# Moving the start-up loads to one queue, and reordering one job's weight work on ScalarE and VectorE

## What was changed

The loads that ACT's queue issued at the start (two weight pairs, five small vectors, two tensors of bias bits) are issued by SP's queue instead, behind x and c of tile 0 and ahead of x of tile 1 and the turn of k; the small ones now stand ahead of the weight pairs. In ACT's job the output copy comes before the high copy of the previous unit. In DVE's job the maxima and reciprocals come first, then the sum of this job's own unit (it was the next job's unit, at the end of the job, with unit 0 ahead of the loop), then the low copy of the previous unit, then the low halves.

```diff
--- before.py
+++ after.py
@@ -281,6 +281,14 @@
 
             load_x(0)
             load_c(0)
+            for at, src in ((0, exps), (4, bexps), (8, mask_weight), (12, scale), (13, biasscale)):
+                n = src.shape[0]
+                sp.dma_start(small[:, at:at + n], src.rearrange("(a n) -> a n", a=1).to_broadcast([P, n])
+                             ).then_inc(small_in, 16)
+            for k, src in enumerate((pbias, nbias)):
+                sp.dma_start(bits[:, k, :], src.rearrange("(p j) n -> p (j n)", p=P)).then_inc(small_in, 16)
+            load_w(0)
+            load_w(1)
             load_x(1)
             turn_k(0)
             load_c(1)
@@ -492,15 +500,6 @@
                     last = nc.scalar.activation(half, half, ACT.Tanh, scale=0.5)
                 last.then_inc(th_ready, 1)
 
-            for w in range(2):
-                nc.scalar.dma_start(pairs[w][0], pw_t[w // NWCH, w % NWCH]).then_inc(w_in[w], 16)
-                nc.scalar.dma_start(pairs[w][1], nw_t[w // NWCH, w % NWCH]).then_inc(w_in[w], 16)
-            for at, src in ((0, exps), (4, bexps), (8, mask_weight), (12, scale), (13, biasscale)):
-                n = src.shape[0]
-                nc.scalar.dma_start(small[:, at:at + n], src.rearrange("(a n) -> a n", a=1).to_broadcast([P, n])
-                                    ).then_inc(small_in, 16)
-            for k, src in enumerate((pbias, nbias)):
-                nc.scalar.dma_start(bits[:, k, :], src.rearrange("(p j) n -> p (j n)", p=P)).then_inc(small_in, 16)
             c_split(0)
             act.wait_ge(small_in, 16 * 7)
             nc.scalar.activation(coef, small[:, 8:12], ACT.Tanh, scale=0.5).then_inc(coef_tanh, 1)
@@ -516,10 +515,10 @@
                            oacc[:, :, :]).then_inc(bias_out, 1)
             for j in JOBS:
                 t, s = j.t, j.q
+                if j.n > 1 and JOBS[j.n - 2].closes_group:
+                    output(JOBS[j.n - 2].group)
                 if 0 <= j.n - 1 < UNITS:
                     weights_high(j.n - 1)
-                if j.n > 1 and JOBS[j.n - 2].closes_group:
-                    output(JOBS[j.n - 2].group)
                 high_parts(j)
                 if j.n + 1 < UNITS:
                     chunk_tanh(2 * j.n + 2)
@@ -655,21 +654,20 @@
                     ins.then_inc(bias_step, 1)
             maxima(JOBS[0])
             maxima(JOBS[1])
-            weights_sum(0)
             dve.wait_ge(bias_summed, 1)
             nc.vector.tensor_copy(bias_row[:, :].rearrange("p (q j) -> p j q", j=8)[:, 4:8, :],
                                   ffnb.rearrange("p (j q) -> p j q", j=4)).then_inc(bias_out, 1)
             for j in JOBS:
                 t, s = j.t, j.q
-                if 0 <= j.n - 1 < UNITS:
-                    weights_low(j.n - 1)
                 if j.n + 2 < len(JOBS):
                     maxima(JOBS[j.n + 2])
                 if j.n > 1 and JOBS[j.n - 2].closes_group:
                     reciprocals(JOBS[j.n - 2].group)
+                if j.n < UNITS:
+                    weights_sum(j.n)
+                if 0 <= j.n - 1 < UNITS:
+                    weights_low(j.n - 1)
                 low_parts(j)
-                if j.n + 1 < UNITS:
-                    weights_sum(j.n + 1)
                 for k in y_at(t, s, 2):
                     y_split(k)
                 if s == C_LO[steps(t)] and t + 2 < TILES:
```

## The computation

```python
def reference(x, ctx, pweight, nweight, exps, bexps, mask_weight, scale, pbias, nbias, biasscale):
    # 16 heads of 64, causal; softmax over keys in float32
    x = x + attention(query=layernorm(x), key=ctx, value=ctx)
    soft = sigmoid(pweight) - sigmoid(nweight)
    weight = einsum('oin,n->oi', soft, exps * sigmoid(mask_weight)) * scale[0]
    bias_raw = einsum('on,n->o', pbias - nbias, bexps)
    bias = round(abs(clip(bias_raw, -1, 1)) * 15) / 15 * sign(bias_raw) * biasscale[0]
    return x + einsum('bsi,oi->bso', layernorm(x), weight) + bias
```

## The kernel as it stood

| | us |
|---|---|
| median of 3 runs | 1276.34 |
| lowest, highest | 1272.81, 1276.34 |
| the profiled execution: time | 1276.34 |
| the profiled execution: span | 1274.5 |
| PE busy in the span | 1167.0 (92%) |
| DVE busy | 1033.5 (81%) |
| ACT busy | 928.2 (73%) |
| POOL busy | 597.3 (47%) |
| granted TensorE clock, mean | 0.980 |

### Its profile

One profiled execution on the slowest core, in us unless ns is written; L12 is line 12 of the kernel. 1 busy time (PEld: TensorE's weight loads), 2 busy tenths in 40 slices (PEclk: granted clock), 3 DMA queues, 4 the chain that ended last, 5 costly groups with the idle time before them and its releaser, 6 DMA issues.

```text
span 1274.5 us, 29189 instructions
## 1 busy us (share of the span) xinstructions
PE 1167.0 (92%) x11376; PEld 882.4 (69%) x11376; DVE 1033.5 (81%) x1593; ACT 928.2 (73%) x2019; POOL 597.3 (47%) x717
## 2 busy tenths in 40 slices
PE   0767788999999999999999999999999999999998
PEld 0666676677776777777776777777776677777753
DVE  4576679889897888888988888888988888888861
ACT  2788777787777777777787777777777777777730
POOL 3499864433325854334137744333239653422241
PEclk9788799999999999999999999999999999999999
DMA  8988845333326854434326854333238753230013
GB/s 222 322 235 295 297 132 113 93 80 82 83 51 148 169 132 103 115 67 101 67 68 153 179 117 117 72 97 84 70 81 175 165 125 84 68 67 18 18 50 83
DMA packets 228984, 152.92 MB, mean 120 GB/s; under 512 B 204272, under 2 KB 204272, under 8 KB 228848
## 3 DMA queue, kind: packets, MB, share of 16 engines
q1 hardware_dynamic: 227264, 148.92, 47.2%
q10 hardware_dynamic: 1584, 2.14, 0.5%
HBM read 67.15 MB, written 16.78 MB: 66 GB/s over the span
## 4 chain that ended last, share of the span: by engine, by line
PE 63%; DVE 16%; issue 5%; POOL 5%; ACT 5%; DMA 3%; SPq 2%; ACTq 0%; POOLq 0%; DVEq 0%
PE ffnb L391 19%; PE ptb L359 14%; PE oacc L373 7%; PE slot L346 7%; PE slot L347 7%; DVE pt_lo L553 5%; PE oacc L375 4%; DVE stats L567 3%; POOL v L750 2%; ACT pt_hi L453 2%; DVE mx L546 2%; PE slot L391 2%; PE slot L350 1%; DVE ring L602 1%; ACT osb L460 1%
## 5 line engine op out<-in xcount | busy, mean ns | idle before, releaser
L553 DVE SCALAR_TENSOR_TENSOR pt_lo<-ptb,pt_hi 128x384 f16<-128x384 f32 (+2 forms) x688 | 382.7, 597 | 117.1 <-ACT pt_hi L453 114.9
L453 ACT ACTIVATE pt_hi<-ptb 128x384 f16<-128x384 f32 (+2 forms) x688 | 326.3, 527 | 161.0 <-PE ptb L359 159.9
L443 ACT ACTIVATE p<-slot,mx 128x512 f32<-128x512 f32 (+7 forms) x512 | 378.0, 747 | 52.4 <-DVE mx L546 50.3
L391 PE MATMUL ffnb<-wt,yt 128*128 128x512 f16 x1440 | 366.5, 380 | 18.2 <-DVE ring L602 17.6
L546 DVE TENSOR_REDUCE mx<-slot 128x1 f32<-128x640 f32 (+7 forms) x352 | 359.3, 1021 | 21.2 <-PE slot L350 18.5
L359 PE MATMUL ptb<-id,p 128*128 128x128 f32 x2304 | 323.4, 279 | 12.3 <-DVE pt_lo L553 11.3
L346 PE MATMUL slot<-kt,qt 128*128 128x128 f16 (+3 forms) x1056 | 269.7, 285 | 33.0 <-DMA qs<-qt 27.8
L735 POOL TENSOR_TENSOR att<-osb 128x256 f32<-128x256 f32 x128 | 99.6, 778 | 421.9 <-ACT osb L460 401.3
L347 PE MATMUL slot<-kt,qs 128*128 128x128 f16 (+3 forms) x1056 | 269.6, 285 | 0.0
L359 PEld LDWEIGHTS ptb<-id,p 128*128 128x128 f32 x2304 | 245.7, 141 | 20.2 <-issue 17.3
L373 PE MATMUL oacc<-v,pt_hi 128*128 128x128 f16 x2304 | 244.2, 221 | 3.5 <-DVE pt_lo L553 1.9
(11 more groups left out here) (77 smaller groups left out, 1070.7 us busy)
## 6 DMA issues: line engine op xcount, KB each, us to landing
ring<-in_x_dram SPq DMA_DIRECT2D x32, 512.0 KB, 4.9
cin<-in_ctx_dram SPq DMA_DIRECT2D x32, 512.0 KB, 4.0
qs<-qt SPq DMA_DIRECT2D x64, 256.0 KB, 3.8
out_dram<-ring SPq DMA_DIRECT2D x32, 512.0 KB, 2.9
v<-in_L_ffn_pweight_dram SPq DMA_DIRECT2D x20, 512.0 KB, 7.3
kt<-in_L_ffn_nweight_dram SPq DMA_DIRECT2D x15, 512.0 KB, 8.2
kt<-in_L_ffn_pweight_dram SPq DMA_DIRECT2D x5, 512.0 KB, 5.4
ring<-in_L_ffn_pweight_dram SPq DMA_DIRECT2D x5, 512.0 KB, 5.4
```

Source lines behind the costliest of these rows:

```text
L391: last = pe.matmul(dst, yt[:, k % 2, a * KT_N + kk, :], wt[:, c, kk, half * 512:half * 512 + 512], start=r == 0, stop=r == 3 * KT_N - 1)
L443: last = nc.scalar.activation(p32[:, j.par, hh * j.keys:(hh + 1) * j.keys], slot[:, j.par, base:base + j.keys], ACT.Exp, bias=mx[:, j.par, ...
L453: nc.scalar.activation(pt_hi[:, j.par, P * blocks.start:P * blocks.stop], ptb[:, c % 2, 0:P * len(blocks)], ACT.Copy, scale=P_SCALE).then_ ...
L553: nc.vector.scalar_tensor_tensor(pt_lo[:, j.par, cols], ptb[:, c % 2, 0:P * len(blocks)], P_SCALE, pt_hi[:, j.par, cols], ALU.mult, ALU.su ...
```

## Expected

No engine is full in the first 180 us; behind them PE is the bound. The sum -2 + 2.5 + 15 x 0.4, less some 2 us, gives about +4 us: 1280 us, from 1268 to 1291.

## On the chip

Run time went up by 1.2%.

The changed kernel takes 1290.09 us (median of 4 runs, 1289.13 to 1292.59) against 1275.59 us for the kernel before (median of 4, 1272.81 to 1276.34): the ratio is 1.012, with a 95% interval from 1.0099 to 1.0143. That is a loss of 1.2%, clear of the noise. The profiled execution took 1291.95 us with a span of 1290.2 us, 15.7 us more than the span before.

A forecast was written before the change was run, and what follows sets the result against it.

The forecast's parts named there:

- The ring: Each weight unit, PE and VectorE: scores, maxima, sum, low part, PE's turn, next scores; 9.8 us with semaphores against 9.4.
- The gain that was set aside: VectorE's maxima, no longer held by POOL (44.7 us waits), shorten units by 0.4 us; with earlier loads 1265 us; faster 0.27.
- the units' term: The 15 weight units in the first 180 us: each 0.4 us longer, 15 x 0.4, less some 2 us.
- ACT's splits: In the weight units, ScalarE's splits were said to hide some 2 us of the added time.
- Product and sum: VectorE's weight sum in each unit, priced at 2.7 us.
- The start: Loads before the first scores (27.8 us): small ones ahead of weight pairs, k and q turns behind; only 2 us gained.
- the first unit's sum: On VectorE, the first unit's sum falls behind the maxima of job 2: 2.5 us later.
- ScalarE's order: ACT's output (0.60 us) ahead of its high copy delays that copy about 1.5 us, hidden by the sum on DVE.
- What is lost early reaches the end: Behind the first 180 us PE is the bound, so their gain or loss reaches the end unchanged.

## Looking back

### Why the prediction was right in direction and cause, and short in size

The feed-forward weight is made in 16 units, one in each of the first 16 jobs. The main cause of the loss (1290.09 us against 1275.59): on VectorE (DVE), the sum that PE's next weight unit needs was put behind the maxima, which need PE's scores, which PE makes only behind its turn of the previous unit (the matmuls that transpose and sum it). VectorE's low copy, which writes the low half of the weight, frees the PSUM bank for the next turn and was put behind the maxima too. That closes a ring between PE and VectorE, and a unit takes 10.29 us instead of 9.39. With VectorE's new order alone the kernel took 1288.52 us against 1273.27 (ratio 1.0107); with the sum and the low copy in front of the maxima and all else of the change kept, it took 1272.61 us against 1274.68 (ratio 0.9983).

- **The ring was named ahead, and is there.** The prediction said that scores, maxima, sum, low part and PE's turn follow each other in a ring of 9.8 us, longer than the 9.4 us that a unit took. One round measured 9.88 us, and the mean of 14 was 10.30 us. The trace shows it in a pair of waits: the maxima waited 56.9 us for PE's scores at 15 jobs, and PE waited 50.0 us for the low copy at 15 units.
- **The gain that was set aside did not come, as said.** VectorE had waited 44.7 us for POOL. The change removes nearly all of that wait, and the time gets longer: a wait was removed that had slack, and one was put in that has none.
- **The step that failed is the size of the units' term.** The prediction put it at 15 x 0.4 us, less 2 us where ACT's splits (its casts of the normalized x and of ctx to float16) hide the ring. Measured are 10.29 us a unit instead of 9.39, so 15 x 0.90 = 13.5 us. Two things were wrong in it. First, the scores were priced at 0.8 us, a short form. Over the 14 rounds from 48.92 to 193.07 us the terms of the chain, each with the gap behind it, have these means: turn 4.41 us (predicted 4.3; one round holds a stall of 1.60), scores 1.40 (0.8), maxima and reciprocals 1.14 (1.0), product and sum 2.68 (2.7), low copy 0.66 (0.65). The prediction had 0.35 us more for semaphores, while the gaps of the round of 9.88 us add up to 0.10, so in that round the missing scores and the surplus for semaphores nearly cancel: that 9.8 came so close to it is in part luck. Second, 2 us were deducted for ACT, which has no link in these 14 rounds; the 9.4 us of before are a mean over all units and hold the splits already.
- **Product and sum were priced rightly, as a mean.** The product took 1.20 us at 88.28 us, with POOL's subtraction ending at 88.31, and 2.75 us at 107.83, beside a subtraction of POOL from 107.15 to 109.50.
- **The clock makes the ring longer.** In the four windows below (of the changed kernel) PE turns a unit, makes scores, waits mostly idle for VectorE, and turns the next unit. The third number from the end is the granted clock.

```profile
171.90:176.31 4.41, 4.41 (x19) 4.29 (x20) 0.88 (x2) 3.33 (x7) 3.86 (x4) 0.50 1.12 302
176.31:178.24 1.93, 1.93 (x9) 0.89 (x8) 0.00 (x0) 0.58 (x1) 1.93 (x2) 0.51 0.97 209
178.24:182.53 4.29, 1.23 (x19) 0.99 (x17) 4.23 (x5) 3.29 (x6) 1.37 (x2) 0.89 0.00 0
182.53:186.93 4.40, 4.40 (x19) 4.28 (x20) 2.99 (x3) 2.69 (x6) 3.54 (x2) 0.50 0.04 8
```

  In the stretch in which PE was busy for 1.23 of 4.29 us the mean grant was 0.89; in the next it was 0.50, the lower level, 1.2 GHz. Over all units the mean grant is 0.79, where it was 0.83. A 512-wide score matmul takes 0.43 us in the chain at the lower level, a 384-wide one 0.32 us around 105.6 us (grant 0.50) and 0.16 us around 96.5 us (1.00). The Trainium skill, page "TensorE: Matmul & The Clock Gate", says in its Part 1 that an idle array is given 1.2 GHz and a busy one 2.4 GHz, and that back-to-back matmuls at the lower one start every N / 1.2 ns; the trace agrees: the grant is at the lower level behind the mostly idle stretch, and 512 / 1.2 = 427 ns, an estimate by that page, stands against the 0.43 us of the chain. From first to last start, the scores of 14 jobs (all with 256 and 384 keys a row and the first two with 512) took 1.31 us a job on average, and 1.11 us in the kernel before, which ran some of them at the lower level too. That is about 3 us of the 13.5 us, an estimate from these two means (14 x 0.20). No run isolates the clock's share.
- **The start was too kindly judged, and mattered little.** The prediction gave the first scores 2 us for the small loads, now issued first, and charged 2.5 us for the first unit's sum. The first scores came 0.65 us earlier, and the first unit's matmuls 1.24 us later. The 0.65 us is inside the spread of single executions: with the loads in their old place the first scores started at 27.8 to 28.7 us, with the loads moved at 27.2 to 28.1. The reason that the prediction gave fits the trace: the small loads landed 5.75 us earlier, but the turn of k, issued behind the weight pairs, took 7.73 us to issue (3.62 us before) and was done at 16.29 us (15.74 before). The charge for the sum was too small: with VectorE's order alone the first unit came 4.07 us later, with the loads moved alone 1.31 us earlier. These are single executions too; with ScalarE's order alone, which touches nothing ahead of it, the first unit came 1.8 us later. With the loads moved alone the ratio was 1.0000 (0.9986 to 1.0013). The Trainium skill, page "DMA: Bandwidth & Descriptors", section "Issuing engines are not separate DMA queues", says that loads issued by different engines end on the same 16 DMA engines and save only the issuing time; this run agrees.
- **ScalarE's order was judged rightly.** The prediction said that the later high copy hides behind VectorE's sum. In the changed kernel the high copy of one unit is done at 98.57 us and its low copy starts at 100.52; with ScalarE's order alone the ratio was 1.0006 (0.9991 to 1.0022).
- **What is lost early reaches the end.** From the last unit's matmuls to the end of the span it is 1095.7 us before and 1096.7 after, and between 1093.6 and 1096.2 in six variants of the two kernels. PE is the bound there and absorbs none of it.
- **A step taken out of one ring can stand in another.** With the low copy put in front of the maxima again and only the sum behind them, the scores' ring is 0.6 us shorter, yet the kernel took 1284.43 us against 1274.68 (ratio 1.0077). The low copy needs ACT's high copy of what PE has just turned, so turn, high copy, low copy, maxima, sum and turn close a second ring; in the trace VectorE waited 46.2 us for that copy, at 16 units. A unit took 9.63 us, and the first one started 3.3 us later than before; which part of the loss is the second ring's stays open.

### What to carry to other kernels

In a loop in which two in-order engines feed each other twice, look at each engine's order for a step that waits for the other engine's newest result and stands in front of the step that the other engine needs next; add up that ring and compare it with the present period. Price each step from all its forms and both levels of the clock, not from a short one (scores 0.8 us predicted, 1.40 us on average), and deduct nothing for an engine that is not in the ring. A long wait in the list is worth removing only if the order that removes it does not put a wait without slack in its place. Ask also how the move delays the first pass (here 4.07 us with VectorE's order alone).

### What the runs showed of the hardware that was not expected

The main part of PE's turn of a unit takes the same time at both levels of the clock. In the kernel before, its 16 recorded float32 matmuls of 128 columns took 3.89 us with the clock granted at 1.00 and 3.90 us at 0.50:

```profile
37.97:41.86 3.89, 3.89 (x21) 3.88 (x20) 0.85 (x2) 3.55 (x11) 1.66 (x1) 1.00 0.97 331
47.60:51.50 3.90, 3.90 (x17) 3.62 (x16) 0.67 (x3) 3.20 (x11) 2.34 (x1) 0.50 1.05 231
```

PEld (PE's loads of the stationary operand) is busy for 3.88 and 3.62 us of that, so these loads fill the stretch about as fully as the matmuls do. The two matmuls ahead of these 16 do follow the clock: in the changed kernel they took 0.44 us at 101.26 us (granted 1.00) and 0.69 us at 171.90 us (0.50). So the largest term of the ring is not the one that the clock moves most; the scores are. Why the 16 do not follow the clock was not tried.
